# Tap products computed as 128-wide blocks, and Toeplitz loads issued from two engines' queues

## What was changed

Tap products: 8 channels are now one 128 x 128 product (16 products in all for 128 channels) of which only the 8 diagonal 16 x 16 blocks are wanted. VectorE multiplies the bank by a mask that is KSCALE on these blocks and 0 elsewhere, and sums over the 8 columns of blocks; ScalarE's four evacuations are gone. The taps then lie on 128 partitions, and are stored by 8 DMAs. The skip weight is loaded by 8 DMAs of GpSimd's queue in place of one. The tables are made one step earlier (steps 4 to 7), the powers for them too, and the tap products move from steps 10 and 11 to steps 8 and 9. On SyncE, the stores of the taps come ahead of all quad stores. Toeplitz groups 0 and 1 are issued by ScalarE at the end of step 10, 2 and 3 by ScalarE behind its last quad evacuation, 4 to 7 by SyncE behind the gather of team 1.

```diff
-E_STEP = 5
+E_STEP = 4
...
+        def load_toeplitz(queue, g):
+
+            if g >= TSLOTS:
+                queue.wait_ge(s["conv_half"], 2 * (g - TSLOTS + 1))
+            rows = bass.AP(tap_dram, g * GROUP * 2 * (P + S), [[2, P], [2 * (P + S), GROUP], [1, 2 * S]])
+            queue.dma_start(toep[g % TSLOTS].rearrange("p h l c -> p h (l c)"), rows).then_inc(toep_loaded[g % TSLOTS], 16)
...
-            for n in range(QUADS):
+            sp.wait_ge(s["taps_split"], 1)
+            for ch in range(8):
+                rows = bass.AP(tap_dram, ch * 2 * (P + S), [[2 * TAP, TAP], [8 * 2 * (P + S), D // 8], [1, 2 * TAP]])
+                sp.dma_start(rows, taps_hl[ch * TAP:(ch + 1) * TAP, :, :, :].rearrange("p g r c -> p g (r c)")).then_inc(s["taps_stored"], 16)
+            for n in range(2 * QUADS):
                 store_quad(n)
-            sp.wait_ge(s["taps_split"], 4)
-            sp.dma_start(tap_dram[:, 0:S, :].rearrange("h (a r) c -> a h (r c)", r=TAP),
-                         taps_hl[0:TAP, :, :, :].rearrange("p h r c -> p h (r c)")).then_inc(s["taps_stored"], 16)
-            for n in range(QUADS, 2 * QUADS):
-                store_quad(n)
-            sp.wait_ge(s["taps_stored"], 16 * 2)
-            for g in range(GROUPS):
-                if g == 2:
+            for g in range(TSLOTS - SHARED, GROUPS):
+                if g == TSLOTS - SHARED:
 
                     sp.wait_ge(y_back[0][TEAMS - 1], 16 * HALVES)
-                load_toeplitz(g)
+                    sp.wait_ge(s["quad_done"], TEAMS * QUADS)
+                load_toeplitz(sp, g)
...
-            def taps_evac(k):
-                act.wait_ge(s["taps_mm"], k + 1)
-                nc.scalar.activation(taps[0:TAP, 32 * k:32 * k + 32, :].rearrange("p h r -> p (h r)"),
-                                     bank[k % 2][0:TAP, :], ACT.Copy, scale=KSCALE).then_inc(s["taps_evac"], 1)
...
-                if i >= CHUNKS + 2:
-                    taps_evac(2 * (i - CHUNKS - 2))
-                    taps_evac(2 * (i - CHUNKS - 2) + 1)
                 if W_STEP <= i:
                     quad_evac(2 * (i - W_STEP))
+                if i == CHUNKS + 2:
+                    act.wait_ge(s["taps_stored"], 16 * 9)
+                    for g in range(2):
+                        load_toeplitz(act, g)
             for n in range(QUADS, 2 * QUADS, 2):
                 quad_evac(n)
-            act.wait_ge(s["quad_done"], TEAMS * QUADS)
+            for g in range(2, TSLOTS - SHARED):
+                load_toeplitz(act, g)
...
+                    act.wait_ge(s["quad_done"], (1 + PAIR * c // TEAM) * QUADS)
...
-            pool.dma_start(skip[TAP - 1:TAP, :], D_skip.rearrange("(a d) -> a d", a=1)).then_inc(s["cols_loaded"], 16)
+            for ch in range(8):
+                pool.dma_start(skip[ch * TAP + TAP - 1:(ch + 1) * TAP, :], D_skip.rearrange("(g c) -> c g", c=8)[ch:ch + 1, :],
+                               allow_slow_non_contiguous=True).then_inc(s["skip_loaded"], 16)
...
-                if i >= 2:
+                if i >= 1:
                     next(powers, None)
...
-            def split_taps(k):
-
-                per = D // 4
+            def pick_taps(k):
+
+                dve.wait_ge(s["taps_mm"], k + 1)
+                mask = con[:, C_MASK:C_MASK + 8].unsqueeze(1).unsqueeze(3).to_broadcast([P, 4, 8, TAP])
+                i = tt(masked[:, :, :, :], bank[k % 2][:, :].rearrange("p (g c r) -> p g c r", c=8, r=TAP), mask, ALU.mult)
+                i.then_inc(s["taps_evac"], 1)
                 dve.wait_ge(s["taps_evac"], k + 1)
...
+                link(nc.vector.tensor_reduce(taps[:, 4 * k:4 * k + 4, :], masked[:, :, :, :].rearrange("p g c r -> p g r c"), AXX, ALU.add))
+
+            def split_taps():
+
+                dve.wait_ge(s["skip_loaded"], 16 * 8)
+                link(stt(taps[:, :, TAP - 1], skip[:, :], KSCALE, taps[:, :, TAP - 1], ALU.mult, ALU.add))
+                high, low = (taps_hl[:, :, :, c] for c in range(2))
+                link(nc.vector.tensor_copy(high, taps[:, :, :]))
+                tt(low, taps[:, :, :], high, ALU.subtract).then_inc(s["taps_split"], 1)
...
-                if 2 <= i <= 5:
-                    extend(i + 2, 2 ** (i - 2))
+                if 1 <= i <= 4:
+                    extend(i + 3, 2 ** (i - 1))
...
-                if i >= CHUNKS + 2:
-                    split_taps(2 * (i - CHUNKS - 2))
-                    split_taps(2 * (i - CHUNKS - 2) + 1)
+                if i == CHUNKS + 1:
+                    pick_taps(0)
+                    pick_taps(1)
                 if W_STEP <= i:
                     quad_evac(2 * (i - W_STEP) + 1)
+                if i == CHUNKS + 1:
+                    pick_taps(2)
+                    pick_taps(3)
+                    split_taps()
...
-                for j in range(32):
-                    ch = 32 * k + j
-                    o = bank[k % 2][0:TAP, j * TAP:(j + 1) * TAP]
-                    i = mm(o, modes_t[1][:, :, ch], modes_t[0][:, :, ch], start=True, stop=True)
+                for j in range(4):
+                    stationary, moving = (modes_t[t][:, 8 * (4 * k + j):8 * (4 * k + j) + 8, :].rearrange("p h r -> p (h r)") for t in (1, 0))
+                    i = mm(bank[k % 2][:, j * P:(j + 1) * P], stationary, moving, start=True, stop=True)
                 i.then_inc(s["taps_mm"], 1)
...
-                if i >= CHUNKS + 2:
-                    tap_products(2 * (i - CHUNKS - 2))
-                    tap_products(2 * (i - CHUNKS - 2) + 1)
                 if W_STEP <= i:
                     quad(2 * (i - W_STEP))
                     quad(2 * (i - W_STEP) + 1)
                     if i - 3 < CHUNKS:
                         permute(i - 3)
+                if CHUNKS <= i < CHUNKS + 2:
+                    tap_products(2 * (i - CHUNKS))
+                    tap_products(2 * (i - CHUNKS) + 1)
```

More of the change, by code:

```diff
@@ L58 @@
 C_POW = C_BEFORE + P
-C_ALL = C_POW + 8
+C_MASK = C_POW + 8
+C_ALL = C_MASK + 8
 def constants():
@@ L75, in constants @@
     c[:, C_POW:C_POW + 8] = 2.0 ** np.arange(8)
+    c[:, C_MASK:C_MASK + 8] = KSCALE * (np.arange(P)[:, None] // TAP == np.arange(8)[None, :])
     return c
-E_STEP = 5
+E_STEP = 4
 W_STEP = CHUNKS + 4 - QUADS // 2
@@ L136, in build @@
         kbias, netf, eps1, eps4, mhalf = (col[:, i:i + 1] for i in range(5, 10))
-        skip = sb("skip", [TAP, D])
+        skip = sb("skip", [P, D // 8])
         onehot = sb("onehot", [P, HALVES, ROUTES])
@@ L198, in build @@
         tmp = carve(4 * 8 * N).rearrange("p (k m n) -> p k m n", k=4, n=N)
-        modes_t = [carve(D * TAP).rearrange("p (r h) -> p r h", r=TAP) for _ in range(2)]
-        room = [v.rearrange("p r h -> p (r h)")[:, 8 * N * k:8 * N * (k + 1)].rearrange("p (k n) -> p k n", n=N) for v in modes_t for k in range(4)]
+        modes_t = [carve(D * TAP).rearrange("p (h r) -> p h r", r=TAP) for _ in range(2)]
+        room = [v.rearrange("p h r -> p (h r)")[:, 8 * N * k:8 * N * (k + 1)].rearrange("p (k n) -> p k n", n=N) for v in modes_t for k in range(4)]
         re8, ang8, turns8, sin8, cos8, exp8 = room[:6]
-        z8 = modes_t[1].rearrange("p r h -> p (r h)")[:, 2 * 8 * N:4 * 8 * N].rearrange("p (k c n) -> p k c n", c=2, n=N)
+        z8 = modes_t[1].rearrange("p h r -> p (h r)")[:, 2 * 8 * N:4 * 8 * N].rearrange("p (k c n) -> p k c n", c=2, n=N)
         taps = carve(D * TAP)
         tmp_dve = taps[:, 0:4 * 8 * N].rearrange("p (k m n) -> p k m n", k=4, n=N)
-        taps = taps.rearrange("p (h r) -> p h r", r=TAP)
-        taps_hl = carve(D * TAP).bitcast(F16).rearrange("p (h r c) -> p h r c", r=TAP, c=2)
+        masked = carve(D * TAP // 4).rearrange("p (g c r) -> p g c r", c=8, r=TAP)
+        taps = taps[:, 0:D // 8 * TAP].rearrange("p (g r) -> p g r", r=TAP)
+        taps_hl = carve(D // 8 * TAP).bitcast(F16).rearrange("p (g r c) -> p g r c", r=TAP, c=2)
         zeros = carve(GROUPS * GROUP).bitcast(F16)
@@ L227, in build @@
                  "ln4_stats ln4_rstd ln4_nmr squares_ready n4_ready u_hi_done u_ready beta_added conv_half summed gelu_done "
-                 "ln6_rstd tr5 evac5 w_done glu_tanh ln5_stats ln5_rstd brow_set y5_made y5_scaled x3_done "
+                 "skip_loaded ln6_rstd tr5 evac5 w_done glu_tanh ln5_stats ln5_rstd brow_set y5_made y5_scaled x3_done "
                  "skip_cleared stored dve_step act_step pool_step dve_modes").split()
@@ L293, in store_quad @@
                 sp.dma_start(dst, y_quad[:, n % 4, 0:len(blocks), :]).then_inc(quad_stored[n % 4], 16)
[L295 to L300, removed]
             sp.wait_ge(s["taps_zero"], 1)
@@ L398, in table_evac @@
                 act.wait_ge(s["e_tr"], k + 1)
-                nc.scalar.activation(modes_t[k // 4][:, (k % 4) * 4:(k % 4) * 4 + 4, :],
-                                     bank[(7, 3)[k % 2]][:, :].rearrange("p (r h) -> p r h", r=4), ACT.Copy,
+                nc.scalar.activation(modes_t[k // 4][:, :, (k % 4) * 4:(k % 4) * 4 + 4],
```

(21 more changed lines are left out.)

## The computation

```python
def _L0_attn_b_ref(x, A_re, A_im, log_dt, C_re, C_im, D, W_out, b_out, gamma, beta):
    Bsz, L, H = x.shape
    A = A_re + 1j * A_im
    C = C_re + 1j * C_im
    dt = jnp.exp(log_dt)
    dtA = A * dt[:, None]
    Ct = C * (jnp.exp(dtA) - 1.0) / A
    P = jnp.exp(dtA[:, :, None] * jnp.arange(L, dtype=jnp.float32))
    K = 2.0 * jnp.einsum('hn,hnl->hl', Ct, P).real
    ...            # y = causal convolution of x with K, by channel
    y = y + x * D
    y = jax.nn.gelu(y)
    y = y @ W_out + b_out
    y = y[..., :H] * jax.nn.sigmoid(y[..., H:])
    ...            # layer norm with gamma, beta

    x = x + _L0_attn_a_ref(_layernorm(x, axis=-1), ...)
    x = x + _L0_ffn_ref(_layernorm(x, axis=-1), L0_ffn_tile_sigs, L0_ffn_W, L0_ffn_b)
    x = x + _L0_attn_b_ref(_layernorm(x, axis=-1), ...)
    x = x + _L0_ffn_ref(_layernorm(x, axis=-1), L0_ffn_tile_sigs, L0_ffn_W, L0_ffn_b)
```

## Baseline

| what | before |
|---|---|
| time, median of 3 runs | 300.52 us (299.06 to 301.13) |
| profiled execution | 298.83 us, its span 297.0 us |
| mean granted TensorE clock | 0.836 of full speed |
| busy: PE / DVE / ACT / POOL | 172.3 / 203.3 / 131.7 / 102.5 us |
| DMA busy share, 119 to 140 us / 147 to 208 us | 0.10 to 0.26 / 1.01 to 1.10 |
| quad stores 0 to 5 issued / 6 to 11 issued | 121.84 to 143.35 us / 143.97 to 153.50 us |
| last quad evacuation on ScalarE | starts at 149.59 us |
| tap evacuations on ScalarE | 4, of 0.59 to 0.60 us each |
| GpSimd: issue of the skip load / idle before its first mix | 0.57 us / 5.34 us, to 11.62 us |

### One profiled run, no edit

How to read it: one execution, slowest core, us unless ns; L and a number is a source line. 1 busy time by engine, 2 the same in 40 slices (tenths; PEclk the granted TensorE clock), 3 DMA queues, 4 the chain that set the end, 5 groups by cost and what they waited for, 6 DMA issues and landing times.

```text
span 297.0 us, 4242 instructions
## 1 busy us (share of the span) xinstructions
PE 172.3 (58%) x1336; PEld 129.6 (44%) x1336; DVE 203.3 (68%) x687; ACT 131.7 (44%) x321; POOL 102.5 (35%) x114
## 2 busy tenths in 40 slices
PE   0110475587493988999900004994799759998000
PEld 0110342343242555889800004983688536777000
DVE  1989789999999476444328786992147888866055
ACT  2840365763928888422207896061234423223000
POOL 7064026769525331100202004910028810454220
PEclk9999999997668799978975555996589979999755
DMA  6920000112000000211599999999000000045877
GB/s 159 283 70 1 0 1 18 58 52 62 27 2 0 1 1 0 73 38 37 114 313 362 360 348 348 349 348 293 0 2 0 1 0 2 0 141 163 244 207 217
DMA packets 47253, 34.87 MB, mean 117 GB/s; under 512 B 4968, under 2 KB 46064, under 8 KB 47232
## 3 DMA queue, kind: packets, MB, share of 16 engines
q1 hardware_dynamic: 45136, 30.22, 34.2%
q0 software_dynamic: 1376, 4.26, 4.7%
q10 hardware_dynamic: 720, 0.13, 0.2%
HBM read 24.78 MB, written 8.32 MB: 111 GB/s over the span
## 4 chain that ended last, share of the span: by engine, by line
PE 34%; DVE 21%; DMA 18%; ACT 17%; issue 7%; POOL 1%; ACTq 1%; DVEq 0%; POOLq 0%
PE bank L1006 9%; PE bank L1020 6%; DMA toep<-tap_dram 6%; PE bank L1144 5%; ACT xn L353 5%; DMA toep<-y_dram,slot_i 4%; DMA y_dram<-y_quad 4%; PE bank L1048 3%; DVE stat L651 3%; ACT shared L353 3%; DMA z<-y_dram,slot_i 3%; PE bank L984 2%; DMA toep<-in_L_attn_b_C_im 2%; PE bank L1134 2%; ACT shared L378 2%
## 5 line engine op out<-in xcount | busy, mean ns | idle before, releaser
L1119 PE MATMUL bank<-x_sorted,toep 128*128 128x64 f16 x96 | 17.3, 222 | 40.2 <-DVE x_sorted L907 34.5
L594 POOL TENSOR_TENSOR X<-X,bias_nat 128x512 f32<-128x512 f32 x16 | 21.4, 1346 | 41.6 <-DVE X L943 17.7
L651 DVE BATCH_NORM_STATS2 stat<-X 128x6 f32<-128x128 f32 x128 | 27.6, 277 | 4.8 <-DMA X<-in_L_attn_a_x 4.2
L1119 PEld LDWEIGHTS bank<-x_sorted,toep 128*128 128x128 f16 x96 | 10.1, 105 | 40.6 <-DVE x_sorted L907 34.7
L347 ACT ACTIVATE rstd<-mv,col 128x4 f32<-128x4 f32 x32 | 9.3, 291 | 40.6 <-DVE mv L654 39.5
L1020 PE MATMUL bank<-w_sorted,x_sorted 128*128 128x128 f32 x184 | 25.8, 301 | 1.6 <-DVE x_sorted L802 1.4
L1006 PE MATMUL bank<-perm,shared 128*128 128x368 f32 x64 | 26.5, 568 | 0.0
L1020 PEld LDWEIGHTS bank<-w_sorted,x_sorted 128*128 128x128 f32 x184 | 24.6, 212 | 3.4 <-ACT x_sorted L385 1.6
L1006 PE MATMUL bank<-perm,X 128*128 128x368 f32 x64 | 21.9, 501 | 5.3 <-issue 5.3
L565 POOL TENSOR_TENSOR mixd<-shared 128x256 f32<-128x256 f32 x8 | 5.9, 741 | 45.1 <-ACT shared L353 45.1
L1006 PEld LDWEIGHTS bank<-perm,shared 128*128 128x128 f32 x64 | 15.4, 243 | 13.2 <-issue 9.5
(11 more groups left out here) (208 smaller groups left out, 514.3 us busy)
## 6 DMA issues: line engine op xcount, KB each, us to landing
toep<-tap_dram SPq DMA_DIRECT2D x6, 2048.0 KB, 17.1
y_dram<-y_quad SPq DMA_DIRECT2D x20, 256.0 KB, 2.4
shared<-tap_dram SPq DMA_DIRECT2D x2, 2048.0 KB, 18.8
X<-in_L_attn_a_x SPq DMA_DIRECT2D x8, 256.0 KB, 5.3
out_y<-X SPq DMA_DIRECT2D x8, 256.0 KB, 3.4
w_sorted<-wT SPq DMA_DIRECT2D x23, 64.0 KB, 1.9
y_dram<-y_quad SPq DMA_DIRECT2D x4, 192.0 KB, 3.0
shared<-in_L_ffn_W SPq DMA_DIRECT2D x1, 512.0 KB, 6.4
```

What stands on the lines that cost most here:

```text
L594: tt(xv, xv, bias_nat[:, :, :].unsqueeze(1).to_broadcast([P, PAIR, HALVES, D]), ALU.add).then_inc(s["biased"], 1)
L651: i = nc.vector.bn_stats(stat[which - 1][:, c, q, :], src[:, q, :])
L1119: mm(o, near[:, :, 0], u, start=True, stop=False)
```

## A guess before measuring

It took quads, their evacuation and stores to bound the kernel up to team 1's gather, then Toeplitz traffic to the convolution's end. Terms of -5.5 and -1.5 us summed to -7 us: 293.5 us, range 288 to 300.

## Measured

Run time went up by 0.73%.

The changed kernel takes 301.2 us (median of 26 runs, 298.12 to 303.47); the kernel before took 299.06 us (26 runs, 296.22 to 302.55) on the same chip. The ratio is 1.0073, 95% interval 1.0046 to 1.0099: slower by 0.7%. The profiled execution has a span of 299.9 us in place of 297.0 us.

The account below looks back on a forecast made before the run.

Parts of the forecast that it names:

- The wait of 5.7 us for loads in the convolution goes: In the convolution: loads moved before 153.5 us end TensorE's wait for loads; the main term, -5.5 us.
- Tap products of 10.0 us shrink to about 4 us: On the chain before the gather of team 1: tap products shrink to 32 passes, estimated at 4 us.
- The gather of team 1 moves 1.5 us earlier, 6 us saved against 4 to 5 us lost: Time of team 1's gather: smaller tap products against added VectorE work, queued quad stores and ScalarE's stop; second term, -1.5 us.
- ScalarE stops for the tap stores, then issues two loads, before it can evacuate chunk 7, and this costs: Step 10: quads 6 to 11 wait for ScalarE, an issue taking up to 6.1 us; part of 4 to 5 us lost.
- The seven extra skip loads fill idle time of GpSimd: At the kernel's start: the added skip loads fill GpSimd's idle time; no size given.
- The strongest way to the other side, about 304 us: ScalarE's stop and loads beside stores delay last quad store and gather by 8 us or more, outweighing 5.5 us; slower 0.10.

## Afterwards

### Why the prediction was wrong

The prediction was 293.5 us, faster by over 1% with a chance of 0.76; the measured time was 301.2 us, 0.7% slower than the kernel before and outside the range of 288 to 300 us.

The main cause of the slowdown is the traffic of Toeplitz groups 0 and 1 beside the quad stores, with a smaller part from ScalarE's time of issuing them. The quads have four slots: a quad can only be evacuated when the store four before it has landed, and the gather waits for the last store. With these two loads moved behind the stores the kernel took 292.8 us, 0.978 of the kernel before, where the change as made has 1.007. With one load of 2 MB beside the stores, whose issue took 0.39 us, the ratio was 0.996 against 0.979 without it (traced spans 296.5 and 289.0 us). The rest, from 0.996 to 1.007, is the second load: its traffic and its 4.0 us of issuing, which no run takes apart.

Groups 2 and 3, which ScalarE issues behind its last evacuation, hold up the last store as well: it took 10.4 us to land beside them, and 7.1 us with all loads behind the stores, and team 1's first chunk was added 2.9 us later (165.5 against 162.6 us). The whole time was the same even so (291.55 and 291.0 us).

In the changed kernel's own trace the two causes lie behind each other. Its last quad evacuation starts at 155.17 us, 10.4 us later than in the kernel with ScalarE's wait but no early load (144.73 us). Of these, 6.2 us are there at quad 7 (147.10 against 140.94 us): ScalarE, away for its issues, sorted chunk 7 late, TensorE began quads 6 and 7 4.4 us later, and they ran 1.8 us longer at the lower clock. The other 4.3 us are waits for slots. But the traffic does not need ScalarE's absence: with the one early load, ScalarE was back in time and the last evacuation still came 5.8 us later, from waits for slots of 6.1 and 6.3 us.

ScalarE's line of chunk 7 in the changed kernel, with the wait before it:

```profile
141.92 0.82 ACT L387 COPY x_sorted<-bank 128x368 f32<-128x368 f32 x1 [12.71 <-issue]
```

- **The wait of 5.7 us for loads in the convolution goes: right in size, in part by luck.** It was put at 5.5 us, and the convolution shrank from 28.8 to 22.7 us. But the early loads of groups 0 and 1 were not what it needed, so the gain had another cause than the one given: with them behind the stores the convolution also took 22.7 us (181.8 to 204.5 us), and with the new taps and all loads where the kernel before has them, the wait was 0.6 us.
- **Tap products of 10.0 us shrink to about 4 us: right in size.** One of the two steps is on the chain and took 1.78 us, so about 3.6 us for two (an estimate). The masks and sums cost 0.69 + 1.04 us each in the profile, 6.9 us for four, where 5.6 us was assumed.
- **The gather of team 1 moves 1.5 us earlier, 6 us saved against 4 to 5 us lost: the step that failed.** Its result, team 1's first chunk ready to add, came 9.4 us later (175.6 against 166.2 us; 7.2 us in a second traced execution). The prediction priced ScalarE's stop and issuing and took the traffic as no more than before, since the gather shares the engines with two loads in either kernel. It put the slowing of the quad stores themselves at nothing: the median quad store took 7.1 us between 136 and 158 us, against 2.4 us with the loads behind them. The gather, for which it did count the shared engines, took 6.5 us, less than the 7.5 us before. The TensorE time of 6.84 us that it gave to quads 6 to 11 is that of quads 4 to 9, which changes nothing in the sum.
- **ScalarE stops for the tap stores, then issues two loads, before it can evacuate chunk 7, and this costs: wrong for the stop, right for the issues.** A wait of 8.2 us with no load behind it left the kernel at 291.6 us, since quad 4 had to wait for its slot anyway. The two issues kept ScalarE for 4.4 us more, and chunk 7 was sorted at 141.9 in place of 137.1 us. With both loads issued one step later, behind quad 4, team 1's first chunk was added at 170.2 us in place of 175.6 us; of that kernel's four times two were about 5 us under the change as made and two equal to it, so what the issues cost in the whole time stays open.
- **The seven extra skip loads fill idle time of GpSimd: nearly right.** The eight issues took 3.91 us, and the first mix began 0.5 us later.
- **The strongest way to the other side, about 304 us: right for the most part, but with a chance of 0.10.** The last quad store and the gather were to be pushed back by 8 us or more, which outweighs the 5.5 us gained, and they came 9.4 us later. It named ScalarE's stop and the loads beside the stores as the causes; the stop was none.

What the sum missed on the good side is as large as the loss. With the new taps and the old places of the loads the kernel took 291.0 us, 8.6 us under the kernel before, and its last quad evacuation started at 145.08 us in place of 152.55 us. In the kernel before, TensorE came to quads 4 to 11 only behind the second step of tap products, at 139.4 us, and the last two evacuations then waited 3.8 and 5.6 us for slots. The quad stores that landed slowly there are those behind the one tap store: up to its issue at 143.40 us the six quad stores took a median of 2.3 us, from then on those of 256 KB took a median of 6.1 us, and the tap store itself 5.1 us. That the tap store slows them is not shown by a run of its own (team 0's gather falls into the same stretch), and the better run changes the tap products, their steps and the order of the stores together; which of them gives how much was not taken apart.

The last quad evacuation of VectorE in the kernel before:

```profile
152.55 0.56 DVE L810 COPY y_quad<-bank 128x384 f32<-128x384 f32 x1 [5.57 <-DMA y_dram<-y_quad]
```

With loads from ScalarE's queue beside them, the stores of SyncE's queue took 7.1 us in place of 2.4 us. The Trainium skill, page "DMA: Bandwidth & Descriptors", section "Issuing engines are not separate DMA queues", says that DMAs issued by different engines run on the same 16 DMA engines and interleave, and that a second issuing engine only saves issue time. The trace agrees: the second queue did not keep the loads out of the stores' way, and the two loads were issued in 4.4 us of ScalarE's time and none of SyncE's.

The DMA row of the quad stores in the stretch from 136 to 158 us (KB each, median us from issue to landing), of the kernel after, of the kernel with all loads in their old places, and of the kernel before, where it holds quad 4's store (2.3 us) and five issued behind the tap store:

```profile
y_dram<-y_quad SPq DMA_DIRECT2D x10, 256.0 KB, 7.1
```

```profile
y_dram<-y_quad SPq DMA_DIRECT2D x10, 256.0 KB, 2.4
```

```profile
y_dram<-y_quad SPq DMA_DIRECT2D x6, 256.0 KB, 5.8
```

### What to carry to other kernels

- DMA engines that look idle ahead of a burst are not free if short stores there hold buffer slots on the critical path. Price a bulk load beside them by what each store's landing grows by, times the rounds of slots, and not by the free bandwidth. Here that is 7.1 less 2.4 us, for two rounds of four slots: about 9 us as an estimate, where the last evacuation came 10.4 us later.
- Before moving loads earlier, ask how much earlier they must be. Here all but 0.6 of 5.7 us of waiting in the convolution went as soon as the new taps let SyncE come to the first load 7.5 us sooner, and the early loads of groups 0 and 1 bought nothing more.
- A stop of an engine costs only what its next work could have used: 8.2 us of ScalarE's waiting were free, because a slot came free at the same moment.

### What was not expected of the hardware

The second issue of a 2 MB load took 4.01 us of ScalarE's queue, where the first took 0.39 us, with four quad stores, issued from 136.21 us on, in flight beside them; in the kernel before, SyncE's longest issue of such a load was 6.1 us. ScalarE evacuated nothing in these 4 us.

TensorE, idle for 7.1 us before quads 6 and 7, ran them at the lower clock. The windows of the kernel after and of the kernel with the loads in their old places (length, then busy us of PE, PEld, DVE, ACT and POOL, granted clock, DMA share, GB/s):

```profile
142.00:147.00 5.00, 3.69 (x17) 3.72 (x18) 0.00 (x0) 1.75 (x3) 0.00 (x0) 0.50 1.08 368
```

```profile
142.00:147.00 5.00, 3.04 (x25) 2.67 (x23) 1.25 (x2) 1.17 (x2) 1.99 (x2) 1.00 0.94 218
```

At a granted clock of 0.50, the 1.2 GHz level, two quads took 3.77 us on the chain; the same 16 passes for quads 0 and 1 took 2.02 us in the kernel before, in a window at 1.00. So the delay of the quads cost another 1.8 us of TensorE time. The kernel with the loads in their old places was idle for 3.1 us before these quads and kept the higher clock.
